# Masks of GpSimd held back, ScalarE's loop begun at the first seeds, and unread matmuls placed anew in a two-layer decoder

## The edit

Six things are changed. GpSimd's first masks of "x0" wait until both gated sums are done (`m_yz`), and its first mask of "s1" waits for VectorE's two quarters. ScalarE's two seeds for the first normalisation move from the end of the mamba block to the head of `group`, so the loop's body begins with them. Two unread matmuls each come behind steps 10 and 13 of TensorE's mamba loop where a feed-forward is hidden in it, one behind that loop, and one more behind the output projection; the one at the start of each attention has half the columns. VectorE's constants are split: the scaled query biases are made behind the gated sums, with a semaphore of their own that ScalarE waits for, and the rounded weights of the last feed-forward behind the first mamba block. TensorE waits for the latter only in `ffn_out`.

```diff
@@ -214,7 +214,8 @@
 
         mamba_in, rest_in, const_in = sem("mamba_in"), sem("rest_in"), sem("const_in")
         conv_w_ready, neg_a_ready, exp_a_ready = sem("conv_w_ready"), sem("neg_a_ready"), sem("exp_a_ready")
-        zeroed, v_cleared, rounded, fixed_ready = (sem(n) for n in ("zeroed", "v_cleared", "rounded", "fixed_ready"))
+        zeroed, v_cleared, rounded, fixed_ready, bq_ready = (
+            sem(n) for n in ("zeroed", "v_cleared", "rounded", "fixed_ready", "bq_ready"))
 
         x_tok_in, x_pad_in, ctx_in, out_done, out_free = (
             sem(n) for n in ("x_tok_in", "x_pad_in", "ctx_in", "out_done", "out_free"))
@@ -397,10 +398,10 @@
                     pe.wait_ge(m_dbx, g * UNITS + n * HALVES)
                 nc.tensor.matmul(MBB, sel[:, n:n + 1].to_broadcast([PARTS * 2 * STATE, 128]), bc[:, :], start=True, stop=True).then_inc(m_bb, 1)
 
-            def keep_clock(bank, n):
+            def keep_clock(bank, n, cols=TOK):
 
                 for _ in range(n):
-                    nc.tensor.matmul(bank, ident, W("w1")[:, 0:TOK], start=True, stop=True)
+                    nc.tensor.matmul(bank[:, 0:cols], ident, W("w1")[:, 0:cols], start=True, stop=True)
 
             def ffn_hidden(g, f):
                 if f:
@@ -409,6 +410,7 @@
                                  start=True, stop=True).then_inc(q_h, 1)
 
             def ffn_out(g):
+                pe.wait_ge(fixed_ready, 1)
                 pe.wait_ge(q_fp8, g * FFN_TILES + FFN_TILES)
                 for s in range(SG):
                     nc.tensor.matmul(tiles(FOUT)[:, s, :], ones_row, b2_q[:, :], start=True, stop=False)
@@ -465,6 +467,10 @@
                             pe.wait_ge(q_added, before + 1)
                         keys_and_values("x0", g, 0).then_inc(kv0, 1)
 
+                    if before is not None and n in (F_ADD, F_NORM):
+                        keep_clock(MS, 2)
+                keep_clock(MS, 1)
+
                 w_out = W("w_out").rearrange("p (j r) -> p j r", j=HALVES)
                 for p in range(PAIRS):
                     pe.wait_ge(m_yz, pair_count(g, p))
@@ -474,7 +480,7 @@
                             mm = nc.tensor.matmul(tiles(MOUT[p])[:, s, :], yz[:, j, t:t + 128], w_out[:, j, :],
                                                   start=(j == 0), stop=(j == HALVES - 1))
                     mm.then_inc(proj[0], 1)
-                keep_clock(IDLE, 3)
+                keep_clock(IDLE, 4)
 
             def attention(chain, g, following=None):
                 steps = STEPS * len(chain)
@@ -562,7 +568,7 @@
                 project(0)
                 for p in range(1, PAIRS):
                     turn_pair(before, g, p)
-                keep_clock(IDLE, 1)
+                keep_clock(IDLE, 1, TOK // 2)
                 for k in range(NS - 1):
                     scores(k)
                 for k in range(steps + TURN_X - QUADS + 1):
@@ -671,7 +677,6 @@
             pe.wait_ge(const_in, 32)
             pe.wait_ge(m_silu, 4)
             mamba(0)
-            pe.wait_ge(fixed_ready, 1)
             with pe.Fori(0, GROUPS - 1) as g:
                 group(g, g + 1)
             group(GROUPS - 1)
@@ -786,7 +791,6 @@
                 act.wait_ge(kv0, g + 1)
                 take_k("x0", 0)
                 take_v("x0", 0)
-                rstd_seed(0, g, PAIRS)
 
             def attention(chain, g, following=None):
                 steps = STEPS * len(chain)
@@ -885,6 +889,7 @@
                 rstd_seed(5, g)
 
             def group(g, following=None):
+                rstd_seed(0, g, PAIRS)
                 attention(["x0"], g)
                 experts(g, following)
                 attention(["s1", "x1"], g, following)
@@ -907,7 +912,7 @@
             for j in range(HALVES):
                 softplus_log(0, j)
             mamba(0)
-            act.wait_ge(fixed_ready, 1)
+            act.wait_ge(bq_ready, 1)
             with act.Fori(0, GROUPS - 1) as g:
                 group(g, g + 1)
             group(GROUPS - 1)
@@ -1017,11 +1022,14 @@
                 link(nc.vector.tensor_tensor(res[:, :, :], out_f16[:, :, :], xs[5][:, :, :], ALU.add))
                 statistics(5, res, slice(0, SG))
 
-            def fixed_tiles():
+            def scaled_biases():
                 dve.wait_ge(const_in, 32)
                 dve.wait_ge(rest_in, 16)
                 for a, scaled in bq_scaled.items():
-                    nc.vector.tensor_scalar(scaled[:, :], W(f"{a}_bq"), ATTN[a]["scale"], None, ALU.mult)
+                    bq = nc.vector.tensor_scalar(scaled[:, :], W(f"{a}_bq"), ATTN[a]["scale"], None, ALU.mult)
+                bq.then_inc(bq_ready, 1)
+
+            def rounded_weights():
                 nc.vector.tensor_copy(w2_fp8[:, :], W("ffn_w2"), saturate=False)
                 nc.vector.tensor_copy(b2_f16[:, :], W("ffn_b2")).then_inc(rounded, 1)
                 dve.wait_ge(rounded, 1)
@@ -1047,8 +1055,6 @@
                 dve.wait_ge(m_h, g * UNITS + UNITS)
                 dve.wait_ge(c_in[(STATE - 1) % NCS], (g + 1) * (STATE // NCS) * 16)
                 link(nc.vector.tensor_tensor(yz[:, j, :], h[last][:, j, :], c_s[(STATE - 1) % NCS][:, :], ALU.mult))
-                if before is None:
-                    fixed_tiles()
                 dve.wait_ge(m_silu, g * 4 + 4)
                 dve.wait_ge(m_y, g * SUMS + SUMS)
                 for p in range(PAIRS):
@@ -1056,6 +1062,8 @@
                     nc.vector.tensor_tensor(yz[:, 0, t], MY[:, 0, t], silu_z[:, 0, t], ALU.mult)
                     link(nc.vector.tensor_tensor(yz[:, j, t], yz[:, j, t], MY[:, j, t], ALU.add))
                     nc.vector.tensor_tensor(yz[:, j, t], yz[:, j, t], silu_z[:, j, t], ALU.mult).then_inc(m_yz, 1)
+                if before is None:
+                    scaled_biases()
                 dve.wait_ge(x_tok_in, g * 16 + 16)
                 for p in range(PAIRS):
                     seqs = slice(p * PAIR, (p + 1) * PAIR)
@@ -1236,6 +1244,7 @@
                 delta_x(0, j)
             mamba(0)
             assert links[0] == FRONT_LINKS, links[0]
+            rounded_weights()
             with dve.Fori(0, GROUPS - 1) as g:
                 group(g, g + 1)
                 assert links[0] == FRONT_LINKS + DVE_LINKS, links[0]
@@ -1267,6 +1276,10 @@
                 for i in range(SG * len(chain)):
                     a, s = chain[i // SG], i % SG
                     after_seq(pool, chain, g, "k", i)
+                    if i == 0 and a == "x0":
+                        pool.wait_ge(m_yz, g * PAIRS + PAIRS)
+                    if i == 0 and a == "s1":
+                        pool.wait_ge(at[a, "km0"], g * (QUADS // 2) + QUADS // 2)
                     if i >= 2:
                         after_step(pool, chain, g, "s", (i - 1) * QUADS - 1)
                     for half in range(int(i == 0 and a == "s1"), 2):
```

## What the kernel has to compute

```python
x = _layernorm(x + mamba(x))              # d_inner 256, 16 states, conv of 4 taps
x = _layernorm(x + xattn(x, ctx, ctx))    # 120 keys
x = _layernorm(x + experts(x))            # 8 experts, top 2, and 2 shared tiles
x = _layernorm(x + self_attn(x))          # 128 keys, own residual inside
x = _layernorm(x + xattn2(x, ctx))        # 120 keys
x = _layernorm(x + ffn(x))                # hidden and w2 rounded to fp8, b2 and the sum to fp16
# in mamba, for each step t and state n:
h = exp(dt_t * A) * h + dt_t * B_t * x_t
y = sum_n h[n] * C_t[n] + xconv * Dp
out = (y * silu(z)) @ W_out.T
# float_quantize of w2 and b2 is of constants: it depends on no token
```

## The kernel as it stood

| what | value |
|---|---|
| median of 3 runs | 961.3 us (960.41 to 962.27) |
| the profiled execution's own time | 963.56 us |
| its span | 961.6 us |
| busy PE / DVE / ACT / POOL | 818.1 / 728.6 / 517.0 / 372.4 us |
| chain that ended last | PE 49%; DVE 29%; issue 14%; ACT 5%; POOL 2% |
| mean granted clock | 0.946 |
| granted clock, 316 to 334 us (second group's start) | 0.78 |
| granted clock, 334 to 350 us (attention behind it) | 0.97 |
| granted clock, 776 to 782 us (last group's start) | 0.78 |

### One profiled run, no edit

One profiled execution on the slowest core, in us unless ns is written; L12 is line 12 of the kernel. 1 busy time (PEld: TensorE's weight loads), 2 busy tenths in 40 slices (PEclk: granted clock), 3 DMA queues, 4 the chain that ended last, 5 costly groups with the idle time before them and its releaser, 6 DMA issues.

```text
span 961.6 us, 16169 instructions
## 1 busy us (share of the span) xinstructions
PE 818.1 (85%) x4506; PEld 446.4 (46%) x4506; DVE 728.6 (76%) x1714; ACT 517.0 (54%) x2194; POOL 372.4 (39%) x263
## 2 busy tenths in 40 slices
PE   6666999899776799999987699989987779799975
PEld 2222555566333354656532255555642335455642
DVE  0899674788999675678999967478899977666871
ACT  3542565488543185368843256448865318327861
POOL 1376213434275341353256621234417634144410
PEclk9799999999999799999999799999999889899995
DMA  5221000001021100000112100000102100000000
GB/s 213 77 76 36 12 1 2 1 2 50 12 77 46 35 1 2 2 1 1 51 44 76 35 15 1 2 1 1 41 11 78 54 12 1 1 1 1 2 1 11
DMA packets 12175, 26.15 MB, mean 27 GB/s; under 512 B 1520, under 2 KB 1904, under 8 KB 11952
## 3 DMA queue, kind: packets, MB, share of 16 engines
q1 hardware_dynamic: 12080, 25.04, 8.1%
HBM read 23.86 MB, written 1.18 MB: 26 GB/s over the span
## 4 chain that ended last, share of the span: by engine, by line
PE 49%; DVE 29%; issue 14%; ACT 5%; POOL 2%; DVEq 1%; POOLq 0%; ACTq 0%
PE ps L508 11%; DVE h L1009 11%; PE ps L519 6%; DVE d_bx L1001 5%; PE ps L532 4%; PE ps L603 3%; PE ps L356 2%; PE ps L640 2%; ACT prob L802 2%; DVE prob_T L1088 2%; PE ps L430 2%; PE ps L427 2%; PE ps L548 1%; DVE res L1209 1%; PE ps L491 1%
## 5 line engine op out<-in xcount | busy, mean ns | idle before, releaser
L802 ACT ACTIVATE prob<-ps,n_max 128x120 f32<-128x120 f32 (+1 forms) x768 | 268.2, 388 | 24.1 <-DVE n_max L1080 24.1
L1273 POOL TENSOR_TENSOR k_exp<-k_T,const_w 128x960 f32<-128x960 f32 (+1 forms) x92 | 169.8, 1865 | 232.7 <-ACT k_T L755 156.8
L1262 POOL TENSOR_TENSOR hc<-h,c_s 128x512 f32<-128x512 f32 x124 | 156.9, 1268 | 165.0 <-DVE h L1009 165.0
L508 PE MATMUL ps<-k_exp,q_T 128*128 128x480 f32 (+1 forms) x384 | 194.3, 590 | 4.0 <-DVE k_exp L1074 3.7
L1080 DVE TENSOR_REDUCE n_max<-ps 128x4 f32<-128x480 f32 (+1 forms) x192 | 127.7, 665 | 72.7 <-PE ps L508 70.7
L802 ACT ACTIVATION_READ_ACCUMULATOR prob<-ps,n_max 128x1 f32 x768 | 178.6, 233 | 0.0
L741 ACT ACTIVATE ps<-dt,neg_a 128x508 f32<-128x508 f32 x128 | 87.8, 687 | 133.2 <-DVE h L1009 132.5
L1009 DVE TENSOR_TENSOR_SCAN h<-ps,d_bx 128x512 f32<-128x512 f32 x128 | 154.2, 1211 | 0.0
L439 PE MATMUL ps<-hc,const_w 128*128 128x512 f32 x248 | 130.6, 649 | 15.6 <-POOL hc L1262 15.5
L519 PEld LDWEIGHTS ps<-const_w,prob 128*120 128x120 f32 (+1 forms) x768 | 88.0, 138 | 113.5 <-ACT prob L802 69.5
L1088 DVE COPY prob_T<-ps 120x512 f32<-120x512 f32 (+1 forms) x192 | 130.7, 681 | 9.4 <-PE ps L532 4.8
(11 more groups left out here) (142 smaller groups left out, 1082.7 us busy)
## 6 DMA issues: line engine op xcount, KB each, us to landing
c_s<-c_rows SPq DMA_DIRECT2D x64, 256.0 KB, 3.2
rest_w<-rest_w_dram SPq DMA_DIRECT2D x1, 2888.0 KB, 11.6
x_pad<-x_pad_dram SPq DMA_DIRECT2D x4, 262.0 KB, 3.1
x<-x_tok_dram SPq DMA_DIRECT2D x4, 256.0 KB, 2.9
out_dram<-x SPq DMA_DIRECT2D x4, 256.0 KB, 2.1
mamba_w<-mamba_w_dram SPq DMA_DIRECT2D x1, 818.0 KB, 4.6
u<-conv_rep_dram SPq DMA_DIRECT2D x1, 512.0 KB, 5.6
ctx_T<-ctx_T_dram SPq DMA_DIRECT2D x4, 120.0 KB, 2.7
```

The source lines that it names most:

```text
L508: nc.tensor.matmul(S[k % NS][:, 0:HQ * keys], q_T[:, s * LEN:(s + 1) * LEN], k_exp[s % 2][:, q * HQ:(q + 1) * HQ, 0:keys], start=True, sto ...
L802: ex = nc.scalar.activation(prob[k % NP][:, h_, 0:keys], S[k % NS][:, h_ * keys:(h_ + 1) * keys], ACT.Exp, bias=n_max[k % NP][:, h_:h_ + 1 ...
L1262: nc.gpsimd.tensor_tensor(hc[i % (2 * NM)][:, :], h[n % NM][:, j, :], c_s[n % NCS][:, :], ALU.mult).then_inc(m_hc, 1)
L1273: nc.gpsimd.tensor_tensor(*masked_k(s, half, 2, ATTN[a]["keys"]), ALU.mult).then_inc(at[a, "km"], 1)
```

## A guess before measuring

At the joins one chain of short VectorE, TensorE and ScalarE steps was taken to set the end. Savings of 3 + 1 + 2.5 + 3 + 1 + 6 = 16.5 us, less a little, gave 945 us, range 939 to 952.

## Timing with the edit

Faster: a run takes 1.6% less time than it did.

The changed kernel took 945.5 us (median of 4 runs, 944.4 to 948.1) against 961.2 us (4 runs) before, a ratio to the kernel before of 0.984 with a 95% interval of 0.9815 to 0.9865. The profiled execution took 946.5 us; its span is 944.7 us against 961.6 us, its mean granted clock 0.965 against 0.946.

What follows compares the result with a forecast made beforehand.

Steps and rivals of the forecast that it cites:

- VectorE and GpSimd no longer exclude each other's masks at the start of self attention: Self-attention starts: VectorE's two first masks, 3.00 us, take about 0.7 us each alone; 1.5 us earlier four times, 6 us.
- Unread matmuls: Joins and attention starts: unread matmuls should keep TensorE's full clock; terms of 3 us and about 1 us.
- the clock at three joins: Joins from state-space stage to attention: keeping the full clock gives about 1.5, 1 and 0.5 us.
- the halved one: Unread matmul at attention starts, half the columns: up to 0.4 us four times; the fourth idle one takes some back.
- First join: Prologue: casts of 1.76 and 1.80 us moved behind the first normalisation, where VectorE idles, free about 3 us.
- Masks held back until the gated sums are done: Joins inside the loop: GpSimd's masks stop stretching a gated product; 0.7 us back, 0 to 0.7 us net each.
- ScalarE's loop start: Where the loop turns: starting at the seeds hides ScalarE's copy coming 1.36 us late, at two joins; 2.5 us.

## Looking back

### Why the time was right, and which steps behind it were not

The forecast was 945 us, from a sum of 16.5 us; the kernel took 945.5 us, 15.7 us less than before. One term of the sum was for the most part not there, one was credited to an edit that is not needed for it, and that the total came within 1 us is partly luck: with the self-attention wait alone added to the kernel before, the four joins came out 3.4 us shorter though nothing was changed in them, since half clock fell at other places. A join is the stretch from GpSimd's last product of a mamba block to the first exponential of the cross attention behind it; half clock is TensorE at 1.2 and not 2.4 GHz.

- **Main cause: VectorE and GpSimd no longer exclude each other's masks at the start of self attention.** The forecast gave this 1.5 us at each of four starts, 6 us. Added alone to the kernel before, GpSimd's wait for VectorE's two quarters made it 6.1 us faster (ratio 0.9937, interval 0.9918 to 0.9956); removed alone from the changed kernel it cost 6.9 us, more than any other part undone. Before, GpSimd's mask ran from 180.65 to 183.05 us, and VectorE's second quarter ended at 183.61 us, 0.56 us behind it; run in turn, VectorE's two quarters take 1.29 us and GpSimd's mask 1.90 us. The first exponential then comes 1.0 us earlier and the last one 1.4 us. The Trainium skill says in "SBUF — State Buffer", section "Who interferes with whom", that a VectorE instruction with two SBUF inputs contends with a GpSimd instruction that reads SBUF, over ports that are an exclusive lock, and that the order of issue decides who is blocked. The trace agrees, by the numbers just given. With that wait alone the profile shows 4.4 us in the four stretches from the first mask to the last exponential; unchanged joins gave 3.4 us more, and 2.0 us were lost elsewhere. The changed kernel's own profile shows 3.4 us in those stretches, since in two groups TensorE ran at 0.62 and 0.71 of full clock.

- **The joins: 11.9 of the 16.9 us by which the profiled span is shorter, from several causes together.** Undone one at a time, the unread matmuls lengthen the four joins by 4.9 us, and the other edits by under 2 us each. 3.1 us of the first join are in none of these, since two edits give them, each by itself. What is left is not told apart by a run; part of it is where half clock fell.

- **Unread matmuls: right in mechanism, too small at the joins.** The forecast was 3 us for the clock at three joins and about 1 us for the halved one, less what the additional one takes back. With the unread matmuls as before, the four joins took 1.7, 1.5, 1.0 and 0.6 us more, 4.9 us in all, and the granted clock over the second was 0.89 and not 1.00. The largest was the first, for which the forecast had at most 0.4 us. The whole kernel lost only 2.6 us by the medians, with intervals that still overlap, as half clock fell at other places; the 4.9 us are of one profiled execution each.

- **First join: right size, but counted for one of two edits that each give it.** The forecast credited 3 us to moving VectorE's casts of constants behind the gated sums. The sums did begin 3.07 us earlier after GpSimd's last product (1.31 against 4.38 us). But with all constants put back ahead of the sums the ratio stayed at 0.984, and the sums began at 89.73 and not 89.62. The casts had been long only because GpSimd's masks ran beside them: 1.76 and 1.80 us then, 0.41 and 0.21 us without. With the masks let go again and the casts moved, the sums also began 1.31 us after the last product. So holding the masks back or moving the casts is enough, and the second of the two adds nothing that shows.

- **Masks held back until the gated sums are done, inside the loop: small, as forecast, and not separated from nothing.** 0.7 us was to come back, 0 to 0.7 us net at each join. The variance steps pay 0.44 us where a product had paid 1.43 us at the second group's join and 0.70 and 0.73 us at the last two. Without that wait the kernel took 947.6 us, 1 us more by the ratios, too little for the intervals to separate.

- **ScalarE's loop start: the step that failed.** Beginning ScalarE's loop with the two seeds of the normalisation was to give 2.5 us, since ScalarE's copy of the transposes came 1.36 us late where the loop turns. The copy is no longer late, but VectorE turns its own loop at the same place: 2.73 us pass between its last normalisation and its first maximum, which then comes 1.96 us behind the first score and not 1.01 us as in the last group. With the seeds put back behind the mamba block, the copy was 1.18 us later and the first maximum only 0.22 us; the profiled span stayed at 944.7 us, and the time was 1.1 us more by the ratios, whose intervals are too wide to tell it from nothing or from 2.5 us. What the forecast took for slack on VectorE (it waited 4.40 us for the score before) held 2.7 us or more that a faster neighbour lays bare. That these are the turn of the loop is read from the rows and not shown by a run of its own.

Undone one at a time the edits cost 6.9, 2.6, 1.1, 1.0 and 0 us, 11.6 us in all; with the 3.1 us of the first join that either of two edits gives, that is 14.7 of the 15.7 us. The sum is rough, as the interval of each ratio is about 2 us to either side.

What stays open is where half clock falls. Over the first scores of self attention it met two of four starts in the changed kernel, and the same two with the seeds or the constants put back; none without the wait for the gated sums or without the new unread matmuls; the last one in the kernel before, and the last one and part of the third in the changed kernel without the self-attention wait; and one in the kernel before with only that wait. It needs no halved matmul there, since the kernel before has all columns, and the halved one does not suffice, since with it in place and the wait for the gated sums removed all four starts had full clock. What TensorE did just before does not tell them apart either: in the 4 us before the clock fell in the second group it was busy for 2.87 us, and in the same 4 us, counted back from VectorE's first mask, of the kernel without the wait for the gated sums, where the clock stayed full, for 2.87 us too. All columns alone in the changed kernel were not tried.

### What to carry to other kernels

Where a short VectorE instruction takes as long as the GpSimd instruction beside it, look at the end times of both, and let the one that the chain needs first run first; at the start of a stage a single wait was worth 6.1 us here, in four groups together. When TensorE's clock changes between two kernels, compare stretches that the edit did not touch as well: here unchanged joins differed by 3.4 us, which a total alone would have put down to the edit. When two edits remove the same collision, count its cost once: only undoing them one at a time shows that one is idle. Before a gain is credited where one engine is late out of its loop, look at how long after its own last instruction each other engine can start the next pass.

### What the runs showed of the hardware beyond that

- The turn of a loop leaves an engine idle for more than 2.5 us even if what it waits for is there: 2.57 to 2.89 us of "issue" on ScalarE (seeds last in its body), 2.73 us and more on VectorE. Where ScalarE's program runs straight on into the last group, its copy followed the transposes within 0.1 us (787.72 to 787.82). The Trainium skill states in "Advanced Engine Details and Errata", section "Control Flow Timing", about 108 ns for a compare-and-branch; the rows here are over twenty times that, so the branch itself is not what takes the time.
- A cast of 1x128 elements on VectorE took 1.80 us beside a GpSimd mask and 0.21 us alone. Size tells nothing about such a wait.
- TensorE's clock can fall to half in a stretch where it is almost always busy: in 401 to 405 us of the changed kernel it was busy for 3.77 of 4.00 us at 0.62 of full clock, after idle times of 0.62 and 0.52 us before 398.90. Removing a wait elsewhere in the program moved such spots to another group, so one profile's gain at one place should be read from places with equal clock.
